# Complex attention, interactions and measurement on one core: waits and loads of the interactions moved to other places, the late logarithms of the measurement moved ahead of the amplitude squares, two fused layer-norm operations

**Profiler page.** How to read it: one execution, slowest core, us unless ns; L and a number is a source line. 1 busy time by engine, 2 the same in 40 slices (tenths; PEclk the granted TensorE clock), 3 DMA queues, 4 the chain that set the end, 5 groups by cost and what they waited for, 6 DMA issues and landing times. The chain is left out here.

```text
span 1524.9 us, 27936 instructions
## 1 busy us (share of the span) xinstructions
PE 1378.9 (90%) x10097; PEld 1275.8 (84%) x10097; DVE 1043.0 (68%) x1880; ACT 875.9 (57%) x1524; POOL 271.1 (18%) x161
## 2 busy tenths in 40 slices
PE   6899979999999999997599999999998884999886
PEld 5899879999999999997589898887887874787775
DVE  5600128888889889888243356677889775888973
ACT  3422347777777667666234256666776664655453
POOL 2500003353345237223100100100000000000000
PEclk9999999999999999998789999999999996998998
DMA  7233321141222135114845657769977955643301
GB/s 235 83 118 120 114 83 56 55 138 67 98 96 96 58 122 178 55 55 116 217 102 147 140 154 236 214 179 294 267 216 232 271 187 205 217 179 110 125 1 56
DMA packets 76931, 217.01 MB, mean 142 GB/s; under 512 B 7040, under 2 KB 13504, under 8 KB 72768
## 3 DMA queue, kind: packets, MB, share of 16 engines
q1 hardware_dynamic: 70112, 176.28, 33.2%
q0 software_dynamic: 6752, 39.85, 12.1%
HBM read 131.69 MB, written 84.41 MB: 142 GB/s over the span
## 5 line engine op out<-in xcount | busy, mean ns | idle before, releaser
L67 PE MATMUL bank<-T_then_woT_then_measT_hi,fold_then_intT_hi 128*128 x768 | 220.7, 287 | 9.1 <-DVE fold_then_intT_lo L978 6.0
L68 PE MATMUL bank<-T_then_woT_then_measT_lo,fold_then_intT_hi 128*128 x768 | 217.8, 284 | 0.0
L69 PE MATMUL bank<-T_then_woT_then_measT_hi,fold_then_intT_lo 128*128 x768 | 217.8, 284 | 0.0
L67 PE MATMUL bank<-q_then_out_parts,T_then_woT_then_measT_hi 128*128 128x256 f32 x512 | 152.3, 297 | 20.4 <-DMA q_then_out_parts<-attended 10.6
L67 PEld LDWEIGHTS bank<-T_then_woT_then_measT_hi,fold_then_intT_hi 128*128 128x128 f32 x768 | 147.8, 192 | 13.1 <-issue 6.7
L67 PE MATMUL bank<-fold_then_intT_hi,attn_hi 128*128 128x512 f32 x384 | 150.8, 393 | 2.2 <-DVE attn_lo L1521 2.2
L68 PE MATMUL bank<-fold_then_intT_lo,attn_hi 128*128 128x512 f32 x384 | 150.1, 391 | 0.0
L69 PE MATMUL bank<-fold_then_intT_hi,attn_lo 128*128 128x512 f32 x384 | 149.8, 390 | 0.0
L69 PE MATMUL bank<-q_then_out_parts,T_then_woT_then_measT_lo 128*128 128x256 f32 x512 | 148.4, 290 | 0.0
L68 PE MATMUL bank<-q_then_out_parts,T_then_woT_then_measT_hi 128*128 128x256 f32 x512 | 148.4, 290 | 0.0
L68 PEld LDWEIGHTS bank<-T_then_woT_then_measT_lo,fold_then_intT_hi 128*128 128x128 f32 x768 | 148.0, 193 | 0.0
(11 more groups left out here) (253 smaller groups left out, 3722.5 us busy)
## 6 DMA issues: line engine op xcount, KB each, us to landing
attended<-oT_split SPq DMA_DIRECT2D x17, 2048.0 KB, 7.2
q_then_out_parts<-attended POOLq DMA_DIRECT2D x64, 512.0 KB, 8.7
carry<-states SPq DMA_DIRECT2D x34, 768.0 KB, 6.6
states<-z_out SPq DMA_DIRECT2D x32, 768.0 KB, 4.3
folded_weights<-fold_out SPq DMA_DIRECT2D x32, 384.0 KB, 2.3
carry<-folded_weights SPq DMA_DIRECT2D x32, 384.0 KB, 4.5
cosines_of_pairs<-cosines SPq DMA_DIRECT2D x34, 256.0 KB, 2.4
carry<-cosines_of_pairs SPq DMA_DIRECT2D x34, 256.0 KB, 3.4
```

Source lines behind the costliest of these rows:

```text
L67: nc.tensor.matmul(out, lh, rh, start=first, stop=False)
L68: nc.tensor.matmul(out, lh, rl, start=False, stop=False)
L69: return nc.tensor.matmul(out, ll, rh, start=False, stop=last)
```

**Old kernel.**

- time, median of 3 runs: 1526.23 us (1523.32 to 1527.62)
- the profiled execution: 1526.73 us, span 1524.9 us
- TensorE matmuls busy: 1378.9 us, 90% of the span
- VectorE busy: 1043.0 us, 68%
- ScalarE busy: 875.9 us, 57%
- GpSimd busy: 271.1 us, 18%
- mean granted TensorE clock: 0.955
- first attention banks of the interactions emptied: 752.45 us, first weights turned from 755.53, attention of step 1 from 772.57
- interactions' last store issued: 1278.78 us; first instruction of the measurement 1282.49
- TensorE idle at that seam: 19.98 us before 1282.53
- tail: last measuring matmul, last layer, last GELU: 1505.37 us, 1511.40 to 1516.91, 1521.29
- in the tail's chain: table load for the square root 1.28 us, low half of the amplitudes begun at 1510.67 behind three layer-norm operations of tile 6

**Task.**

```python
def enc(W1, b1, g, be, W2, b2):                     # one for the real, one for the imaginary side
    h = gelu(_ln(x @ W1.T + b1, g, be))
    return (h @ W2.T + b2).reshape(Bsz, N, D)       # Bsz 1024, N 4 states, D 512
# complex attention among the 4 states of a token, 8 heads
w = softmax(sqrt(ar ** 2 + ai ** 2 + 1e-08) * HD ** (-0.5))
attn_r = out_r @ Wo_r.T + bo_r;  attn_i = out_i @ Wo_i.T + bo_i
# interactions
R = einsum('bnd,ned->bne', attn_r, int_Wr) - einsum('bnd,ned->bne', attn_i, int_Wi)
I = einsum('bnd,ned->bne', attn_r, int_Wi) + einsum('bnd,ned->bne', attn_i, int_Wr)
phase = arctan2(Ii * Rj - Ri * Ij, Ri * Rj + Ii * Ij)      # for each pair of states i, j
f = cos(phase) * strength[..., None]
# measurement
sup_r = einsum('bijd,bjd->bd', f, R);  sup_i = einsum('bijd,bjd->bd', f, I)
norm = sqrt(sum(sup_r ** 2 + sup_i ** 2, axis=-1, keepdims=True) + 1e-08)
sup_r = sup_r / norm;  sup_i = sup_i / norm
mr = sup_r @ meas_Mr.T - sup_i @ meas_Mi.T
mi = sup_r @ meas_Mi.T + sup_i @ meas_Mr.T
out = gelu(_ln(sqrt(mr ** 2 + mi ** 2) @ post_W.T + post_b, post_g, post_be))
```

**Modification.** In the interactions ScalarE's wait for the stores of the attended rows moves from the head of its stream to its first write of z. TensorE waits for the emptied banks after two of the first turns, VectorE forms the weight differences of state 0 first, and the strengths' halves at step 2. The measurement rows are loaded by GpSimd's queue behind the last attended rows instead of SyncE's. SyncE issues the first tile's second half of the cosines, and the store of the last step's first tile, ahead of the last cosine store. In the measurement the logarithms of the tile after next always go ahead of the squares of the amplitudes; for the last tile the norm's square root is taken between the two squares, and the layer norm of tile 6 goes behind the low half of tile 7. The layer norm is two operations instead of three: (y - mean) * g, formed in `layer`, and then times the inverse deviation plus the shift.

```diff
--- before.py
+++ after.py
@@ -1225,24 +1225,23 @@
                     store_z(s - 2, 1)
                 if 1 <= s <= STEPS:
                     load_others(s - 1, 0)
-                if s == STEPS - 2:
-                    sp.wait_ge(s_tf, turn_0(N))
-                    for ri, src in enumerate((meas_r, meas_i)):
-                        sp.dma_start(rows[:, ri], src.rearrange("(m p) d -> p m d", p=P)).then_inc(s_meas, 16)
                 if s == STEPS - 1:
                     first_tile_old()
+                if s == STEPS:
+                    first_tile_cosines(1)
+                if s == STEPS:
+                    store_z(s - 1, 0)
                 if 2 <= s:
                     store_cosines(s - 2, 1)
                 if s == STEPS - 1:
                     first_tile_mags()
-                if 1 <= s <= STEPS:
+                if 1 <= s < STEPS:
                     store_z(s - 1, 0)
                     load_others(s - 1, 1)
                 if s == STEPS - 1:
                     first_tile_cosines(0)
                     first_tile_rest()
                 if s == STEPS:
-                    first_tile_cosines(1)
                     post_rows()
             for k in range(TT):
                 sp.wait_ge(s_st[k], 16 * STEPS)
@@ -1263,6 +1262,9 @@
                 seam.load_out(pool, o_dram, s)
                 if s % NQ == 2 and s // NQ < N - 1:
                     load_rows(s // NQ + 1)
+            pool.wait_ge(s_tf, turn_0(N))
+            for ri, src in enumerate((meas_r, meas_i)):
+                pool.dma_start(rows[:, ri], src.rearrange("(m p) d -> p m d", p=P)).then_inc(s_meas, 16)
 
         @block.tensor
         def _(pe):
@@ -1289,8 +1291,9 @@
             def attn(s):
                 n, q = step_of(s)
                 if s == 1:
-                    pe.wait_ge(s_ahi0, n_a)
                     for t in range(n_t):
+                        if t == 2:
+                            pe.wait_ge(s_ahi0, n_a)
                         turn_int(n, t)
                 pe.wait_ge(s_oin, 16 * RI * HC * (s + 1))
                 for j, (ri, m) in enumerate(AJ):
@@ -1367,6 +1370,9 @@
 
             def k1(s, t):
                 act.wait_ge(s_zf, s * n_z + 3 * t + 1)
+                if s == 0 and t == 0:
+
+                    act.wait_ge(seam.s_stored, 16 * (NQ * KD + 2))
                 if s:
 
                     act.wait_ge(s_st[t], 16 * s)
@@ -1430,7 +1436,6 @@
                     act.wait_ge(s_cst[1], 16 * sum(job[2] == 1 for job in JOBS))
                     nc.scalar.activation(cos[:, 1], inv[:, 1], ACT.Square).then_inc(shared.s_inv, 1)
 
-            act.wait_ge(seam.s_stored, 16 * (NQ * KD + 2))
             act.wait_ge(s_tiny, 1)
             for s in range(STEPS):
                 n, q = step_of(s)
@@ -1624,8 +1629,7 @@
                                                    scalar=shared.st_half[:, 0, i, j:j + 1], in1=shared.gain0[:, j],
                                                    op0=ALU.mult, op1=ALU.add).then_inc(shared.s_g, 1)
 
-            dve.wait_ge(shared.s_st, 16)
-            nc.vector.tensor_scalar(shared.st_half[:], shared.st[:], -0.5, None, ALU.mult).then_inc(shared.s_half, 1)
+            int_differences(0)
             for s in range(STEPS):
                 n, q = step_of(s)
                 turning = q == 1
@@ -1650,7 +1654,10 @@
                 if 2 <= s:
                     products(s - 2, 1, False)
                 attn_sum(s)
-                if q == 0:
+                if s == 2:
+                    dve.wait_ge(shared.s_st, 16)
+                    nc.vector.tensor_scalar(shared.st_half[:], shared.st[:], -0.5, None, ALU.mult).then_inc(shared.s_half, 1)
+                if q == 0 and n:
                     int_differences(n)
                 if 2 <= s:
                     cosines(s - 2, 1)
@@ -1733,8 +1740,8 @@
         s_sf, s_shi, s_slo, s_sneg = sem("supT_filled"), sem("sup_squares_ready"), sem("supT_lo"), sem("supT_negated_lo")
         s_mf, s_a2, s_asum, s_amp = sem("meas_filled"), sem("amp_squares_ready"), sem("amp2_ready"), sem("amp_ready")
         s_pf, s_phi, s_plo = sem("ampT_filled"), sem("ampT_hi"), sem("ampT_lo")
-        s_yf, s_y, s_yst, s_var, s_std, s_rstd, s_yn, s_yg, s_yb = (sem(n) for n in (
-            "post_filled", "y_rows", "y_stats", "y_variance", "y_std", "y_rstd", "y_normed", "y_scaled", "y_ready"))
+        s_yf, s_y, s_yst, s_var, s_std, s_rstd, s_yg, s_yb = (sem(n) for n in (
+            "post_filled", "y_rows", "y_stats", "y_variance", "y_std", "y_rstd", "y_scaled", "y_ready"))
         s_out, s_gelu = sem("out_stored"), sem("gelu_ready")
         B_SUP, B_M, B_AMP, B_Y, B_N = 0, 2, 4, 5, 6
         TB = 2
@@ -1970,17 +1977,16 @@
                 negate(t)
                 if t + 1 < TILES and late_first(t + 1):
                     gains(t + 1)
-                if t + 2 < TILES and NLATE[t + 2] < 2:
+                if t + 2 < TILES:
                     inverses(t + 2)
                 if t == TILES - 1:
                     for u in range(NEAR):
                         gelu(u)
-                for o in range(RI):
-                    amplitude_squares(t, o)
-                if t + 2 < TILES and NLATE[t + 2] > 1:
-                    inverses(t + 2)
+                amplitude_squares(t, 0)
+                if t == TILES - 1:
+                    norm(t)
+                amplitude_squares(t, 1)
             t = TILES
-            norm(t - 1)
             amplitude(t - 1)
             deviation(t - 2)
             ampT_hi(t - 1)
@@ -2074,16 +2080,17 @@
                 nc.vector.bn_stats(stats[:, t], y[:, t]).then_inc(s_yst, 1)
                 dve.wait_ge(s_yst, t + 1)
                 nc.vector.bn_aggr(mv[:, t], stats[:, t]).then_inc(s_var, 1)
+                dve.wait_ge(s_var, t + 1)
+                nc.vector.scalar_tensor_tensor(out=y[:, t], in0=y[:, t], scalar=mv[:, t, 0:1], in1=post_g,
+                                               op0=ALU.subtract, op1=ALU.mult).then_inc(s_yg, 1)
 
             def layernorm(t):
                 dve.wait_ge(s_std, t + 1)
                 nc.vector.reciprocal(rstd[:, t:t + 1], std[:, t:t + 1]).then_inc(s_rstd, 1)
                 dve.wait_ge(s_rstd, t + 1)
-                nc.vector.tensor_scalar(y[:, t], y[:, t], mv[:, t, 0:1], rstd[:, t:t + 1], ALU.subtract, ALU.mult).then_inc(s_yn, 1)
-                dve.wait_ge(s_yn, t + 1)
-                nc.vector.tensor_tensor(y[:, t], y[:, t], post_g, ALU.mult).then_inc(s_yg, 1)
                 dve.wait_ge(s_yg, t + 1)
-                nc.vector.tensor_tensor(y[:, t], y[:, t], post_be, ALU.add).then_inc(s_yb, 1)
+                nc.vector.scalar_tensor_tensor(out=y[:, t], in0=y[:, t], scalar=rstd[:, t:t + 1], in1=post_be,
+                                               op0=ALU.mult, op1=ALU.add).then_inc(s_yb, 1)
 
             def post_lo(m):
                 dve.wait_ge(s_thi, m + 1)
@@ -2128,9 +2135,9 @@
                 layer(t - 1)
             t = TILES
             amp_sum(t - 1)
+            norm(t - 1)
+            ampT_lo(t - 1)
             layernorm(t - 2)
-            ampT_lo(t - 1)
-            norm(t - 1)
             layer(t - 1)
             layernorm(t - 1)
```

**After the run.** New time over old: 0.976, so faster.

The changed kernel takes 1487.5 us, median of 6 runs (1483.49 to 1488.73); the kernel before took 1522.82 us beside it (1519.44 to 1527.62, 6 runs). The ratio is 0.976, 95% interval 0.9737 to 0.9783, so 35.3 us or 2.4% are gone. The profiled execution has a span of 1486.0 us where the one before had 1524.9.

What follows compares the result with a forecast made beforehand. The prediction took TensorE to set the pace of the interactions and measurement, so its idle time counts. Its terms, 14 + 3.5 + 7 + 14 + 2, made some 40 us, giving 1486 us, range 1474 to 1500.

Steps and rivals of the forecast that it cites:

- Start of the interactions: Interactions' start: store wait moved, weight difference first, turns about 13 us earlier until the reload limits; 14 us gained.
- Measurement rows: Last attended rows: TensorE's 4.0 us wait goes once the measurement rows load behind them; 3.5 us gained.
- End of the interactions: Interactions' end: cosines issued earlier end ScalarE's 7.75 us wait; last store and stage's end come 7 us earlier.
- Measurement tiles: Measurement: logarithms behind the measuring matmuls remove TensorE's idle time until VectorE limits; 30 to 26 us, four tiles, 14 us.
- The strongest case against the change: Six tiles: ScalarE blocks on VectorE's late products, 3 us or more each, reload still holds start; near 1532 us, slower 0.02.
- Tail: Kernel's end: square-root table load (1.28 us) hidden, last low half no longer behind a layer norm; 2 us gained.

**Why the prediction was right, and which of its terms were off.**

The forecast was 1486 us in a range of 1474 to 1500, faster with 0.95; the kernel takes 1487.5 us, against 1522.8 us before. **The main cause is that TensorE waits less at four places (its idle time fell by 29.4 of the 38.9 us between the two profiled spans; the other 9.5 are the same matmuls at a higher clock), above all at two: the logarithms that kept ScalarE from the next tile (with them alone put back the kernel took 1499.76 us, 12.3 us more, in runs from 1495.21 to 1503.9) and the waits at the start of the interactions (with those alone put back 1498.37 us, 10.9 us more).** The end of the interactions is third (1496.14 us with it alone put back, 8.6 us more), the measurement rows fourth (1491.36 us, 3.9 us more). With the layer norm unfused alone it took 1486.93 us, 0.6 us less. These add up to 35.1 us against the 35.3 measured. That they agree so closely is luck: the changed kernel was not timed beside these kernels, and by the ratios to the kernel before, which was, the same parts come to 9.4, 10.8, 7.5, 4.3 and -1.2 us, 30.8 together, while the new order at the very end, 3.0 us in the profile, was never undone alone. Within the spread of the runs no large part is missing.

- **Start of the interactions, said to be 14 us with the reload as the new limit: right in kind, 3 us too large.** ScalarE's wait of 13.07 us for the stores and TensorE's of 4.91 us for the weight rows' difference went, and TensorE began step 1 at 761.06 us instead of 772.57, 11.5 us earlier although the attention ended 0.8 us later. It stood 4.22 us for the reload of the attended rows. Its first matmuls behind that wait took 0.41 us each at a granted clock of 0.51, those from 764.21 us on 0.28 at 1.00, which ate one more: at the second reload the distance was 11.3 us, and undoing the part cost 10.9. The term was mis-sized because the reload's landing was not put into the sum. It could be read before the change: the four loads were issued from 743.48 us, and the longest took 15.2 us to land, the last at about 760 us, so step 1 could not begin more than some 12 us before 772.57 (an estimate from these rows). The slow matmuls behind a wait were put at nothing. The wait for the difference had a cause that the prediction does not name: VectorE stood 17.38 us for the load of the strengths, until 760.50 us, ahead of its other work there, so without that move the difference would hardly have come earlier.
- **Measurement rows, 3.5 us.** The wait fell from 4.0 to 0.4 us when the rows were loaded behind the attended rows. Undoing it cost 3.9 us by time, but only 1.2 us of wait in the profile (1.6 against 0.4), so the size is not settled: 1 to 4 us. In the kernel before the two loads were issued by different engines, the measurement rows at 1184.68 us by SyncE and the attended rows from 1185.86 by GpSimd, and TensorE still waited. By the Trainium skill (DMA: Bandwidth & Descriptors, "Issuing engines are not separate DMA queues") transfers started by different engines run on the same 16 DMA engines and interleave; the trace agrees, with those 4.0 us against 0.4 once the measurement rows were issued behind the attended ones.
- **End of the interactions, 7 us.** The gains no longer wait (7.75 us before), the last store and the measurement come earlier by the same amount, and the stage behind it keeps its length: 7.6 us in the profile with this part undone, 8.6 us by time.
- **Measurement tiles, 14 us, with VectorE as the next limit: the size came out, the mechanism only in part.** Tiles 3 to 6 took 121.9 us by the starts of their superpositions and take 108.1, 13.7 us less. The prediction put all of it down to idle time of TensorE. Of the 13.7 us, 8.0 are idle time (17.1 us before, 9.1 after), and 5.8 are matmuls at a higher clock (TensorE busy 104.8 us before, 99.0 after), a term that it left out. Its own averages, from 30 to 26 us in four tiles, would make 16 us and not 14; measured, they are 30.5 and 27.0, so it is in part luck that the size was met. VectorE is busy 23.68 of 24.42 us, 25.11 of 25.85 and 29.07 of 30.05 in three of them, so in these three a better order on ScalarE alone could bring little more. In tile 6 VectorE is busy 24.68 of 27.81 us, so it is not VectorE's busy time that sets that tile. The clock: with the logarithms behind, TensorE was idle 3 to 5.5 us in each of these periods and its granted clock was 0.89 to 0.95; now it is 1.00 in two of the four, 0.89 and 0.94 in the others. The strongest case against the change, that ScalarE would now block on VectorE's late products and lose 3 us or more on each tile, did not come true: ScalarE does wait for the products (4.43 us ahead of 1355.22), but the first of the amplitude squares still begins at 1359.97, 2.5 us before the tile is done, and the second then waits 2.15 us for TensorE.
- **Tail, 2 us.** From the end of the last measuring matmul (1505.6 and 1469.7 us) to the first of the last layer it is 5.8 us before and 4.1 after: the load of the square-root table (1.28 us) is done at 1468.61, ahead of the second of the squares, and the low half begins at 1473.10 right behind the high half. The last layer's matmuls take 4.6 instead of 5.5 us, as they reach full clock before their end (a granted clock of 0.63 against 0.50), and the end behind them is 0.5 us shorter, as the second of the last two GELUs no longer waits 0.32 us for VectorE. Together 3.0 us in the profile; no run undoes this part alone.
- **What the prediction left out: the fused layer norm is not free where it stands.** The sum has no term for it. With it undone, tiles 3 to 6 take 2.4 us less, all of it busy time of TensorE at a higher clock, and the tail 1.5 us more, 0.9 of it busy time at a lower clock, and the kernel takes the same time. Its first operation stands ahead of the sum of the amplitude squares and delays it by 0.8 us a tile. With that operation moved to the head of the layer norm, and VectorE's operations otherwise the same, TensorE's idle time falls by 0.8 us in each of tiles 3 and 4 and by 0.1 in tile 5, but tile 6 grows by 1.65 us at a clock of 0.88 instead of 0.94, and the time stays 1487.41 us.

A sum of the predicted terms was 40.5 us, taken from 1526.23; the measured gain is 35.3 from 1522.82. Both the terms and the starting time were somewhat high, which is why the forecast time is only 1.5 us off while the gain was 5 us too large: that closeness is luck, two errors that cancel.

The table loads on ScalarE's path, in the changed kernel's timeline of one tile:

```profile
1355.22 1.34 ACT L1887 ACTIVATE late_root_inverses<-carry,tiny_squared_late 128x512 f32<-128x512 f32 x2 [4.43 <-DVE carry L2007]
...
1356.58 1.28 ACT L1890 ACT_TABLE_LOAD   x1
...
1357.87 1.15 ACT L1890 ACTIVATE late_root_inverses<-late_root_inverses 128x512 f32<-128x512 f32 x2
...
1358.93 1.14 ACT L1895 ACTIVATE carry<-late_root_inverses 128x512 f32<-128x512 f32 x2
...
1359.97 0.58 ACT L1932 ACTIVATE amp_squares<-bank 128x512 f32<-128x512 f32 x1
...
1362.70 0.60 ACT L1932 ACTIVATE amp_squares<-bank 128x512 f32<-128x512 f32 x1 [2.15 <-PE bank L69]
1363.31 1.28 ACT L1940 ACT_TABLE_LOAD   x1
```

A tile pays three: ahead of the logarithm (its first is at 1349.51), of the exponential (1356.58), of the square root (1363.31), 1.28 us each. The Trainium skill (ScalarE: Activation LUTs, "What ACT_TABLE_LOAD costs") gives about 1283 ns for the load, and the trace agrees; the same section adds some 1380 ns of drain to each switch, and here the trace differs: the load began at 1356.58, 0.02 us behind the logarithm, and the exponential at 1357.87, 0.01 us behind the load. Its section "Table sets: the hidden batching unit" names a set that has both logarithm and exponential, so that going from one to the other needs no second load; this program loads between them each time, and the measurement decides for this kernel.

**What to carry to other kernels.**

Look for the engine that is late, not the one that is busy: here the engines' work hardly changed, and 35 us came, directly and by slower matmuls behind them, from waits standing ahead of work that did not need them and from a side job (the logarithms) run just ahead of what the bottleneck waited for. Subtract the next limit before counting such a gain: the reload took 4.2 of the start's 13 + 5 us, and its landing stood in the trace before the change; in tiles 3 to 6, 9.1 of 17.1 us of TensorE's idle time stayed. And a fused operation is to be priced by its place in the queue: two operations instead of three, with one of them put 0.8 us ahead of the sum that others wait for, gained nothing that the time shows.

**What the runs showed of the hardware.**

The granted clock of TensorE added to the cost of waits, and not evenly. Behind the 4.22 us wait for the reload it was 0.51 from 761.06 to 764.21 us, which is the lower of the two levels (1.2 instead of 2.4 GHz), and 1.00 from there. Behind the wait ahead of tile 1 it was full in the changed kernel and not in the kernel with the logarithms put back, though the two kernels have the same order of instructions up to there and waits of nearly the same length, 3.14 and 3.27 us. First the changed kernel, then the other:

```profile
1291.31 7.41 PE L1803 MATMUL bank<-identity,weighted_z 128*128 128x128 f32 x64 [3.14 <-DVE weighted_z L2051]
```

```profile
1291.29 9.04 PE L1803 MATMUL bank<-identity,weighted_z 128*128 128x128 f32 x64 [3.27 <-DVE weighted_z L2053]
```

The period of tile 1 took 23.45 us at a clock of 1.00 in the first and 25.06 us at 0.93 in the second, and also 25.06 us at 0.93 in the kernel before, where the wait was 3.63 us; in none of them is there a wait inside the period. So 1.6 us of a difference between two kernels can be clock in a stretch that the edit does not touch. In tile 6, at equal VectorE work, TensorE's busy time was 25.18 us at 0.94 in the changed kernel and 26.70 us at 0.88 with the layer norm's first operation moved. A gain of 1 us in the order of operations can be hidden by 1.5 us of slower matmuls, and periods should be compared together with their clock. From kernel to kernel with the same measurement stage the clock did repeat: the changed kernel and the three with only the start, the end or the loads of the interactions put back have tiles 3 to 6 within 0.2 us of each other, at 1.00, 1.00, 0.89 and 0.94 each time.
